# Splitting the gated activations of the expert stages on ScalarE and VectorE instead of VectorE and GpSimd

## What was changed

ScalarE makes `high` of chunk k-1 right after the activation of chunk k; VectorE makes `low` of chunk k-1 right after the gating of chunk k, once `high` is there. GpSimd's part is gone. TensorE no longer waits on `g_used` before it overwrites a gate bank, but on the count of finished `hs`.

```diff
-        h_full, h_ready, g_full, g_used, hs_ready = [sem(x) for x in ("h_full", "h_ready", "g_full", "g_used", "hs_ready")]
+        h_full, h_ready, g_full, hs_ready = [sem(x) for x in ("h_full", "h_ready", "g_full", "hs_ready")]
...
-                    pe.wait_ge(g_used, NE * n + e + 1)
+                    if not (first(n) and e < 2):
+                        pe.wait_ge(hs_ready, RA + NP * n + chunks * (e - 1))
...
+            def take_high(n, k):
+
+                act.wait_ge(hs_ready, NP * n + k + 1 + RA)
+
+                act.wait_ge(y_done, NP * n + k + 1)
+                nc.scalar.activation(high[:, k % RH, :], hs[:, k % RA, :], ACT.Copy).then_inc(high_ready, 1)
+
             def pair(n, p, k):
                 act.wait_ge(h_full, NP * n + k + 1)
 
                 act.wait_ge(hs_ready, NP * n + k + 1)
                 nc.scalar.activation(h[:, k % RA, :], psH[k % 2][:, :], fn, bias=w["b1"][:, k:k + 1]).then_inc(h_ready, 1)
+                if k > 0:
+                    take_high(n, k - 1)
+                elif not first(n):
+                    take_high(n - 1, NP - 1)
                 if k == LAG and not first(n):
                     copy(n, p)
 
             over_pairs(act, pair)
+            take_high(NB - 1, NP - 1)
             copy(NB, 0)
...
             dve.sem_inc(hs_ready, RA)
-            dve.sem_inc(g_used, 2)
+            dve.sem_inc(low_ready, RA)
...
-            def take_high(n, k):
-
-                dve.wait_ge(hs_ready, NP * n + k + 1 + RA)
-                if pairs[k][1] == chunks - 1:
-                    dve.sem_inc(g_used, 1)
-                dve.wait_ge(y_done, NP * n + k + 1)
-                nc.vector.tensor_copy(high[:, k % RH, :], hs[:, k % RA, :]).then_inc(high_ready, 1)
+            def take_low(n, k):
+
+                dve.wait_ge(high_ready, NP * n + k + 1)
+                nc.vector.tensor_tensor(low[:, k % RH, :], hs[:, k % RA, :], high[:, k % RH, :].bitcast(F32), ALU.subtract).then_inc(low_ready, 1)
...
                 if k > 0:
-                    take_high(n, k - 1)
+                    take_low(n, k - 1)
                 elif not first(n):
-                    take_high(n - 1, NP - 1)
+                    take_low(n - 1, NP - 1)
...
-        @block.gpsimd
-        def _(pool):
-            pool.sem_inc(low_ready, RA)
-            with pool.Fori(0, NB) as n:
-                for k in range(NP):
-
-                    pool.wait_ge(high_ready, NP * n + k + 1)
-                    nc.gpsimd.tensor_tensor(low[:, k % RH, :], hs[:, k % RA, :], high[:, k % RH, :].bitcast(F32), ALU.subtract).then_inc(low_ready, 1)
```

More of the change, by code:

```diff
@@ L1553, in _ @@
             over_pairs(dve, pair)
-            take_high(NB - 1, NP - 1)
+            take_low(NB - 1, NP - 1)
             add(NB)
-        @block.gpsimd
-        def _(pool):
-            pool.sem_inc(low_ready, RA)
-            with pool.Fori(0, NB) as n:
-                for k in range(NP):
-                    pool.wait_ge(high_ready, NP * n + k + 1)
-                    nc.gpsimd.tensor_tensor(low[:, k % RH, :], hs[:, k % RA, :], high[:, k % RH, :].bitcast(F32), ALU.subtract).then_inc(low_ready, 1)
 def feed_forward(nc, kind, nm, C, X, d):
```

## What the kernel has to compute

```
# kind f0 (two stages): 15 experts + 1 shared, hidden width 128
h = relu(einsum('nd,edh->neh', xt, eW1) + eb1)
ye = einsum('neh,ehd->ned', h, eW2) + eb2
routed = einsum('ned,ne->nd', ye, cw)
x = x + shared + routed

# kind f1 (two stages): 8 experts + 1 shared, hidden width 512
h = gelu(einsum('sd,edf->esf', xf, W1) + b1)
y = einsum('esf,efd->esd', h, W2) + b2
x = x + einsum('es,esd->sd', gate, y) + shared
```

## Baseline

| | |
|---|---|
| median of 3 runs | 4895.44 us (4894.4 to 4899.08) |
| span of the profiled execution | 4885.5 us |
| PE busy | 4029.5 us (82%) |
| DVE busy | 3784.4 us (77%) |
| ACT busy | 2369.2 us (48%) |
| POOL busy | 1656.5 us (34%) |
| line 1564, POOL, `low`, x832 | 1078.4 us, 1296 ns each |
| line 1531, DVE, `high`, x832 | 847.4 us, 1019 ns each |
| line 1545, DVE, `hs`, x832 | 563.3 us, 677 ns each |
| line 1512, ACT, `h`, x832 | 573.2 us, 689 ns each |

### Profiler output for the unedited kernel

How to read it: one execution, slowest core, us unless ns; L and a number is a source line. 1 busy time by engine, 2 the same in 40 slices (tenths; PEclk the granted TensorE clock), 3 DMA queues, 4 the chain that set the end, 5 groups by cost and what they waited for, 6 DMA issues and landing times. The chain is left out here.

```text
span 4885.5 us, 83923 instructions
## 1 busy us (share of the span) xinstructions
PE 4029.5 (82%) x21805; PEld 1994.8 (41%) x21805; DVE 3784.4 (77%) x7100; ACT 2369.2 (48%) x4338; POOL 1656.5 (34%) x1496
## 2 busy tenths in 40 slices
PE   3999967956995895899982699966999999639998
PEld 1434335731223662343332466631322223226665
DVE  5877778754556875777777799976888878869998
ACT  3566633446882343366650244431767667404443
POOL 2111115742222674011112377761000000117777
PEclk8999988978997998799985799986999999859999
DMA  3111110013330002112111000002111010100000
GB/s 93 28 24 26 29 25 0 0 58 80 52 58 24 1 1 62 30 24 29 27 17 39 1 1 0 1 32 57 16 17 20 15 22 15 34 13 1 0 0 18
DMA packets 87903, 120.97 MB, mean 25 GB/s; under 512 B 20686, under 2 KB 53876, under 8 KB 86036
## 3 DMA queue, kind: packets, MB, share of 16 engines
q1 hardware_dynamic: 87128, 116.24, 12.0%
q0 software_dynamic: 384, 0.08, 0.0%
HBM read 86.08 MB, written 32.30 MB: 24 GB/s over the span
## 5 line engine op out<-in xcount | busy, mean ns | idle before, releaser
L1564 POOL TENSOR_TENSOR f_low<-f_hs,f_high 128x512 fp32r<-128x512 f32 x832 | 1078.4, 1296 | 504.9 <-DVE f_high L1531 504.9
L890 DVE TENSOR_REDUCE a_halfmax<-a_row 128x1 f32<-128x512 f32 (+2 forms) x1676 | 842.3, 550 | 312.3 <-PE a_row L753 183.9
L871 ACT ACTIVATE b_prob<-b_st 128x512 f32<-128x512 f32 (+3 forms) x1408 | 821.1, 660 | 378.6 <-PE b_st L820 373.5
L1512 ACT ACTIVATE f_h<-f_psH,f_b 128x512 f32<-128x512 f32 x832 | 573.2, 689 | 800.9 <-PE f_psH L78 782.3
L1531 DVE CAST f_high<-f_hs 128x512 fp32r<-128x512 f32 x832 | 847.4, 1019 | 0.0
L871 ACT ACTIVATE a_prob<-a_st 128x512 f32<-128x512 f32 (+3 forms) x1536 | 640.3, 494 | 412.1 <-PE a_st L820 407.3
L890 DVE TENSOR_REDUCE b_halfmax<-b_row 128x1 f32<-128x512 f32 x1106 | 694.8, 683 | 170.8 <-PE b_row L750 156.4
L1545 DVE TENSOR_TENSOR f_hs<-f_h,f_psS 128x512 f32<-128x512 f32 x832 | 563.3, 677 | 103.1 <-ACT f_h L1512 97.3
L750 PE MATMUL a_row<-a_K,a_Q 96*128 96x512 bf16 (+2 forms) x1676 | 527.6, 350 | 64.2 <-issue 37.8
L820 PE MATMUL b_st<-b_Q,b_K 128*128 128x512 bf16 (+3 forms) x1792 | 531.3, 361 | 57.9 <-ACT b_prob L871 26.3
L733 POOL TENSOR_SCALAR_AFFINE_SELECT a_prob<-a_prob 128x512 f32<-128x512 f32 x256 | 162.4, 634 | 995.2 <-ACT a_prob L871 995.2
(11 more groups left out here) (340 smaller groups left out, 4824.3 us busy)
## 6 DMA issues: line engine op xcount, KB each, us to landing
a_Q<-scratch_q SPq DMA_DIRECT2D x216, 64.0 KB
a_K<-scratch_k SPq DMA_DIRECT2D x216, 64.0 KB
b_Q<-scratch_q SPq DMA_DIRECT2D x216, 64.0 KB
b_K<-scratch_k SPq DMA_DIRECT2D x216, 64.0 KB
f_stage<-in_f_W SPq DMA_DIRECT2D x4, 2304.0 KB, 9.2
scratch_q<-a_piecesq SPq DMA_DIRECT2D x16, 384.0 KB, 2.9
scratch_k<-a_piecesk SPq DMA_DIRECT2D x16, 384.0 KB, 3.3
scratch_q<-b_piecesq SPq DMA_DIRECT2D x16, 384.0 KB, 2.9
```

The source lines that it names most:

```text
L871: nc.scalar.activation(prob[:, s % RING_P, AT_ONCE * part:AT_ONCE * (part + 1), q0:BW], st[x % ST][:, :, q0:BW], ACT.Exp, scale=scale).the ...
L890: return nc.vector.tensor_reduce(halfmax[:, ring % 2, j, qt, half:half + 1], slot[:, 0:width], AX_X, ALU.max)
L1512: nc.scalar.activation(h[:, k % RA, :], psH[k % 2][:, :], fn, bias=w["b1"][:, k:k + 1]).then_inc(h_ready, 1)
L1564: nc.gpsimd.tensor_tensor(low[:, k % RH, :], hs[:, k % RA, :], high[:, k % RH, :].bitcast(F32), ALU.subtract).then_inc(low_ready, 1)
```

## A guess before measuring

VectorE was taken to bound the four-chunk stages and TensorE the one-chunk ones. Two four-chunk stages gain 117 us, less 8 for unevenness: 4895.4 - 109 = 4786 us, range 4768 to 4822.

## On the chip

The kernel now needs 2.3% less time.

The kernel after takes 4777.65 us (4775.04 to 4781.6) beside 4894.92 us for the kernel before: ratio 0.9765, 95% interval [0.9751, 0.9779], 117 us less. The span of the profiled execution is 4779.9 us, that of the kernel before 4885.5.

What follows compares the result with a forecast made beforehand.

Steps and rivals of the forecast that it cites:

- 109 was forecast: Whole kernel: 117 us gained over two four-chunk stages, less 8 us for unevenness, taken off 4895.4 us.
- TensorE will have the most work after, 421 us a stage: Four-chunk stages after: 1856 matmuls at 0.227 us make 421 us, where now 480; 58 us gained a stage.
- 8 us for unevenness: Taken off the gain where ScalarE copies and VectorE adds an output, since VectorE has only 0.1 us to spare.
- VectorE sets the pace, with operations of 1125 and 674 ns: Four-chunk stages before: VectorE's two operations on a chunk set the pace, one chunk taking 1.667 us.
- The subtraction costs VectorE 600 to 680 ns, the copy costs ScalarE 591: Each chunk after: VectorE at 1.27 to 1.35 us with the subtraction, ScalarE at 1.28 us with the copy.
- The stages with one chunk to an expert (f0) gain nothing: One-chunk stages: TensorE sets the pace, busy 205 of 205 us, and still does after; no gain.
- Slower if the subtraction takes VectorE GpSimd's 1.30 us: Expert stages: 1.97 us a chunk, 0.3 more on 576 and 256 chunks, kernel about 5145 us; slower given 0.03.

## Afterwards

### Why the time was right and the reading of the pace was not

**The main cause.** In the stages with four chunks to an expert (f1) of the kernel before, a chunk took 1.66 us because VectorE's cast (the rounding to `high`) did not get done while GpSimd's subtraction (which makes `low`) ran, and the next subtraction needs what the cast writes: 1.30 us of subtraction, 0.29 us until the cast ended, 0.07 us to the next subtraction. Moving the cast to ScalarE breaks that loop, and TensorE, with 0.23 us a matmul, sets the pace. Each such stage went from 478 us to 422.5 and 424.7, 108.4 us for the two. With the cast alone moved to ScalarE, and GpSimd still making the low half at 1.295 us, the stages took 423.4 and 424.8 us, the same. The median fell from 4894.9 to 4777.7 us, by 117.3 us where 109 was forecast. The traces place 108.4 us of that in these stages, and no trace places the last 9.

**"TensorE will have the most work after, 421 us a stage": right.** With one of the six matmuls of a chunk left out, the stages fell further, to 357.1 and 359.3 us. The forecast allowed 8 us for unevenness; the stages, from the first gating to the last, exceed 421 by 1.5 and 3.7, 5.2 us together. A part of it is visible in the timeline of ScalarE after:

```profile
4454.68 0.62 ACT L1514 ACTIVATE f_high<-f_hs 128x512 fp32r<-128x512 f32 x1
4457.77 0.69 ACT L1520 ACTIVATE f_h<-f_psH,f_b 128x512 f32<-128x512 f32 x1 [2.48 <-PE f_psH L78]
```

ScalarE stands still for 2.48 us, although the matmul to which the wait is put down had ended 0.9 us before the activation started. TensorE then waits 0.75 us until it has its PSUM bank back. The chain of waits shows two such places in 400 us, 107.4 us apart, which is two blocks and one turn of ScalarE's loop in the program. That it is the loop's turn is inferred from this spacing and was not tested.

**"VectorE sets the pace, with operations of 1125 and 674 ns": wrong in the mechanism.** The prediction read the stage before as VectorE's two operations, one after the other, with GpSimd's 1298 ns beside them. This is the step that failed. VectorE was busy for the whole stage, but 0.7 us of each cast was waiting for GpSimd. With GpSimd idle and both halves made by VectorE, every cast took 407 to 423 ns, and the stage fell to 449 us although VectorE had an operation more. With half of the gating left out of the kernel before, VectorE had 0.27 us less to do in a chunk, and the stage stayed at 475.9 us: the cast grew from 1125 to 1389 ns. The forecast survived because the change also removed the cast from the loop, and the time after was counted from TensorE and not from VectorE's old durations. That the wrong reading did no harm was luck. By the wrong mechanism, lightening the gating of the kernel before would have been worth about 50 us a stage; it gave 2.

The Trainium skill, page "SBUF — State Buffer", section "Who interferes with whom", says that VectorE's copies and casts in a mode that uses two SBUF ports and GpSimd's operations exclude each other for a whole instruction, and that the one which comes second waits. The traces agree for a cast that comes second: it takes 417 ns by itself and 1.14 us behind a subtraction that has begun. That this cast runs in such a mode is inferred from its waiting. The same section says that a VectorE operation with at most one SBUF input and outside that mode is not affected, and the gating (one operand in PSUM) agrees too: it took 688 ns with GpSimd subtracting beside it and the cast on ScalarE, and 687 ns in the kernel after, with GpSimd idle. By that page VectorE's subtraction, with two SBUF inputs, would contend as well; no run here had it beside GpSimd.

**"The subtraction costs VectorE 600 to 680 ns, the copy costs ScalarE 591": nearly.** They took 685 and 623 ns. VectorE at 1.37 us a chunk by durations, a little above the 1.27 to 1.35 forecast, still lay under TensorE's 1.47. In a row the operations overlap: with five matmuls a chunk, VectorE kept a pace of 1.24 to 1.25 us.

**"The stages with one chunk to an expert (f0) gain nothing": right.** 212.8 and 212.4 us became 212.3 and 213.7. TensorE sets the pace of 1.68 us a chunk there, but only just: with one matmul left out of the kernel before they fell from 212.8 to 208.9 us, to 1.64 us a chunk, near the pace of the loop with GpSimd. In the kernel after, the same omission took them from 212.3 to 182.6.

**"Slower if the subtraction takes VectorE GpSimd's 1.30 us": did not happen.** It took 0.685 us.

**What stays open.** The kernel with only the cast moved has a median of 4788.5 us, 11 us above the kernel after, though their four-chunk stages are equally long. The intervals of the two ratios, [0.9771, 0.9803] and [0.9751, 0.9779], overlap, and no cause was sought outside the expert stages.

### What to carry to other kernels

An operation's mean duration in the profile is not its cost when its minimum is far below its median (here 415 and 1140 ns): look which engine's operation ends shortly before each long one ends. Where a VectorE cast waits for a GpSimd operation and the next GpSimd operation needs that cast, the two add up almost as if they were on one engine, so moving either of them breaks the loop. Here moving the shorter one, the cast, to ScalarE gave stages of 423 to 425 us, and moving the subtraction to VectorE 449. Count the stage after the change from the engine that will then have most to do, by the spacing of its instructions in a stage where it never pauses.

### What the runs showed of the hardware

- A VectorE cast of 128x512 fp32 to fp32r in SBUF took 0.42 us with GpSimd idle; begun during GpSimd's 1.30 us subtraction, it ended 0.28 to 0.30 us after that one had ended, whether it began 0.86 us before that end or, with the gating halved, 0.27 us sooner (1.39 us on the mean).
- The same rounding took ScalarE 0.62 us, and a subtraction of two such tiles took VectorE 0.68 us and GpSimd 1.30.
- TensorE's granted clock stayed at 1.00 (2.4 GHz) in the expert stages when they became denser, from 1542 recorded matmuls in 400 us to 1702.
